# Exps ahead of the safety verdict, a bound in halves, k copies from GpSimd, and halved expert results

## The chip, the cores and the metric

One core of a Trainium2 chip runs the whole kernel. The metric is the device time of one execution in microseconds; the time before is 372.62, the median of three runs (371.12 to 372.86).

## The reference, cut to what matters

An attention block and a mixture-of-experts block, each followed by a layer norm, on x of 2 x 1024 x 128 in float32:

```python
q, k, v = (x @ Wq.T, x @ Wk.T, x @ Wv.T)               # 16 heads of 8
attn = softmax(einsum('bhsd,bhtd->bhst', q, k) * 128**-0.5) + rel_bias
out = layernorm(einsum('bhst,bhtd->bhsd', attn, v)) * gamma + beta
x = layernorm(x + out)
vals, idx = top_k(x @ Wr.T, 2); w = softmax(vals)      # 8 experts
sort_idx = argsort(idx.reshape(-1)); rev = sort_idx // 2
chunks = x[rev].reshape(8, 512, 128)                   # 8 equal chunks
eo = einsum('ecf,efd->ecd', gelu(einsum('ecd,edf->ecf', chunks, W1)), W2)
x = layernorm(x + zeros.at[rev].add(eo * w))
```

## The kernel before, in words

All five engines run programs written out by hand, and order between them is kept by semaphores. An engine works through its queue in program order, so that a wait holds up everything behind it on that engine.

**Start.** TensorE projects x to q and k (L703) into eight PSUM banks: `SLOTS[0]` to `SLOTS[3]` are the tile `s4` (first sequence: q low, q high, k low, k high halves of the tokens), and `LATE` are `bank` and `s2` (second sequence). So that the scores can run in bf16, each float32 operand is split in three bf16 parts, the top one by a cast on ScalarE, the middle and low ones from what is left (`resid`, L1046 on VectorE; `part[1]`, L618 on ScalarE; `part[2]`, L1049 on VectorE). The function `spread` (L351) then issues DMAs that lay these parts out in `q_all` and `k_all`, six for each half of an operand: three of the top part, two of the middle and one of the low. All twelve for the low halves of the first sequence are issued on SP (L380 to L393), followed by the high half of k (six), the zeroing of `maxima`, `toep`, and the high half of q. TensorE's first score group waits for six copies of q low and six of k low.

**Safety verdict.** Softmax is computed without subtracting a row's maximum, which is right as long as no score can be too large. VectorE reduces |q| and |k| over the tokens in four reductions of 1024 columns (`greatest`, L1052), takes the maximum (L1066) and the product `bound` (L1067); TensorE turns it (L886), VectorE sums by head (L1069) and compares with a limit (L1072), which gives `is_safe` and the semaphore `safe_known`. ScalarE, TensorE and VectorE each read `is_safe` and branch: if it is 0, row maxima are computed and the scores done again. With the given data the branch is not entered. ScalarE's first exp stands behind that branch.

**Attention.** The work is a list of 512 score tiles; two of them, 1024 columns, make a group, for which `score_group` (L719) issues the score matmuls and ScalarE one exp (L656) from PSUM to `probs`. There are 256 groups and three PSUM buffers. TensorE's loop (L916) over groups g waits for exp g (`probs_ready`), issues the scores of group g + 3, then the value products (`value_chunk`, L741) of chunks whose probabilities are there, and then other work (`behind`, L844). In unit 0 this other work includes turning the values: v comes in four slots of four chunks; the first is copied by ScalarE (L628) and the second by VectorE (L1077), both behind `v_copied`; the rest goes in quarters (L1131). `bank_is_free(0)` (L825) makes the first value product wait for the copies of both first slots. VectorE reaches its copy only after the verdict, the split of k's high half (L1082 to L1084) and its own branch.

**Routing.** After the last attention unit the router's logits, the top two experts and each token's rank are computed, and the rows are scattered to `by_rank`. TensorE issues matmuls with no use for their result (`keep_clock_up`, L693) where it would idle: 5, 5, then others before the experts.

**Experts.** Eight chunks of 512 rows, in four tiles of 128 (`BLOCK`). For each chunk TensorE turns the gathered rows (L944, read out by VectorE's `copy_rows`), multiplies by W1 (L953), ScalarE applies gelu (L679), TensorE multiplies by W2 (L958) into `SLOTS[4 + c % 2]`, VectorE weighs the four tiles (`weigh_y`, L1396) and GpSimd scatters them to `by_slot`, one indirect DMA for a tile (L580). `chunk_done` (TensorE to VectorE) and `y_ready` (VectorE to GpSimd) count chunks, except in the last, where they count tiles. GpSimd does `take_meta(c + 1)` (L572, L573), which also issues a further gather, ahead of the scatters of chunk c.

**End.** When all scatters have landed, SP issues four loads of `by_slot` (L440), while TensorE runs 12 matmuls of `keep_clock_up` and then sums each token's two rows (L1028); VectorE and GpSimd take statistics, ScalarE normalises (L684) and SP stores.

## Time and profile before

| | us |
|---|---|
| median of three runs | 372.62 |
| profiled execution, its own time | 374.44 |
| its span, first to last instruction | 372.7 |
| PE busy | 339.5 |
| ACT busy | 271.5 |
| DVE busy | 133.4 |
| POOL busy | 111.6 |
| mean granted TensorE clock | 0.96 of full speed |

Times within the profile are microseconds from the start of the span. PE is TensorE, ACT ScalarE, DVE VectorE, POOL GpSimd, SP the engine that issues most DMAs; `q` behind an engine's name is its sequencer. L12 is line 12 of the kernel before. Tiles are named without their number, so `s` is `s4` or `s2`. A matmul of float32 operands leaves two records in the profile. A row that merges several instructions has the start of the first and the time to the end of the last.

### The profile page before, as it was taken

Reading aid. Unit: us, or ns where it says so; the run is one execution under the profiler, and the core shown is the slowest. Engines: PE = TensorE matmul, PEld = TensorE weight load, DVE = VectorE, ACT = ScalarE, POOL = GpSimd, SP = SyncE. Lnnn points to the kernel's source line nnn. Section 1 sums busy time; section 2 is a strip of 40 time slices with the busy share of each in tenths; the row PEclk is TensorE's granted clock in tenths of the full one; section 3 lists DMA queues with packets and bytes.
Section 4 is the critical chain, followed back from the end, with each engine's and each line's share of the span. In section 5 each row is a group of like instructions: output and inputs, shape, how many; then the busy total and the mean of one; then the engine's idle time right before and its main releaser. Section 6 shows DMA issues by size and latency. Waiting matters only on the chain.

```text
span 372.7 us, 6792 instructions
## 1 busy us (share of the span) xinstructions
PE 339.5 (91%) x2746; PEld 133.6 (36%) x2749; DVE 133.4 (36%) x495; ACT 271.5 (73%) x327; POOL 111.6 (30%) x146
## 2 busy tenths in 40 slices
PE   7779999999999999999999999997599999998590
PEld 4322222222232222122223343342234677685240
DVE  4850215447734224413201751543621121322042
ACT  2579999999999999999999999996123422312014
POOL 9100260001500440200260207204264176557422
PEclk9989999999999999999999999999659999999786
DMA  4768529920270014200010001000004233331243
GB/s 138 202 187 204 128 103 378 387 79 2 62 194 6 21 38 130 75 0 3 7 52 2 2 2 45 16 3 30 1 30 146 88 123 127 132 106 43 91 169 113
DMA packets 21629, 34.15 MB, mean 92 GB/s; under 512 B 2685, under 2 KB 15484, under 8 KB 21468
## 3 DMA queue, kind: packets, MB, share of 16 engines
q1 hardware_dynamic: 15980, 16.64, 15.4%
q0 software_dynamic: 5184, 16.34, 12.8%
q10 hardware_dynamic: 432, 0.72, 0.6%
q8 instruction: 22, 0.36, 0.4%
q14 instruction: 11, 0.09, 0.1%
HBM read 13.12 MB, written 14.27 MB: 73 GB/s over the span
## 4 chain that ended last, share of the span: by engine, by line
ACT 48%; PE 36%; DVE 6%; DMA 3%; issue 3%; POOL 2%; DVEq 0%; ACTq 0%; POOLq 0%
ACT probs L656 46%; PE bank L747 9%; PE s L953 7%; PE s L958 7%; PE s L736 5%; PE bank L695 1%; DVE qk_max L1053 1%; DMA xt_sb<-in_x_t 1%; PE bank L778 1%; POOL by_rank L549 1%; DVE stats L1189 1%; PE s L703 1%; PE bank L944 1%; POOL by_slot L580 1%; DMA xg<-by_rank,slot_row 1%
## 5 line engine op out<-in xcount | busy, mean ns | idle before, releaser
L656 ACT ACTIVATE probs<-s 128x1024 f32<-128x1024 f32 x256 | 236.1, 1172 | 3.9 <-PE s L736 2.2
L747 PE MATMUL bank<-probs,v_aug 128*16 128x512 f32 (+1 forms) x1280 | 135.8, 514 | 1.3 <-DVE v_aug L1077 0.8
L549 POOL DMA_INDIRECT by_rank<-pay,row_idx x32 | 31.2, 976 | 82.2 <-DVE pay L1281 73.9
L679 ACT ACTIVATE probs<-s 128x512 f32<-128x512 f32 x32 | 19.1, 597 | 45.3 <-PE s L953 45.3
L736 PE MATMUL s<-q_all,toep 64*128 64x256 bf16 (+1 forms) x384 | 45.9, 311 | 2.7 <-ACT probs L656 0.2
L736 PE MATMUL s<-q_all,k_all 64*128 64x512 bf16 x256 | 41.1, 386 | 1.9 <-ACT probs L656 1.3
L747 PEld LDWEIGHTS bank<-probs,v_aug 128*16 128x16 f32 x1280 | 24.5, 95 | 48.7 <-issue 40.7
L580 POOL DMA_INDIRECT by_slot<-xt_sb,meta_to x32 | 30.8, 963 | 23.5 <-DVE xt_sb L1396 13.6
L527 POOL TENSOR_TENSOR rstd<-var_eps,expo 128x4 f32<-128x4 f32 (+1 forms) x10 | 9.0, 899 | 82.9 <-DVE var_eps L1195 82.9
L958 PE MATMUL s<-w_g,probs 128*128 128x128 f32 x256 | 29.8, 275 | 0.8 <-ACT probs L679 0.8
L736 PEld LDWEIGHTS s<-q_all,toep 64*128 64x128 bf16 x384 | 13.2, 94 | 47.6 <-ACT probs L656 37.8
L958 PEld LDWEIGHTS s<-w_g,probs 128*128 128x128 f32 x256 | 29.1, 192 | 1.6 <-issue 1.6
L953 PE MATMUL s<-xt_sb,w_g 128*128 128x512 f32 x64 | 28.9, 594 | 0.4 <-DVE xt_sb L1393 0.4
L736 PEld LDWEIGHTS s<-q_all,k_all 64*128 64x128 bf16 x256 | 8.7, 94 | 40.2 <-ACT probs L656 35.6
L1174 DVE RECIPROCAL rden<-bank 128x16 f32<-128x16 f32 (+1 forms) x20 | 4.7, 237 | 48.3 <-PE bank L765 48.3
L684 ACT ACTIVATE pay<-s,shift,rstd 128x128 f32<-128x128 f32 x14 | 5.2, 458 | 23.0 <-DVE shift L1428 22.8
L1396 DVE TENSOR_SCALAR xt_sb<-s,meta_w 128x128 f32<-128x128 f32 x32 | 9.3, 345 | 26.3 <-PE s L958 26.3
L1168 DVE COPY out_t<-bank 128x512 f32<-128x512 f32 (+1 forms) x20 | 11.6, 580 | 18.7 <-PE bank L747 18.3
L1393 DVE COPY xt_sb<-bank 128x512 f32<-128x512 f32 x8 | 5.5, 692 | 29.4 <-PE bank L944 29.4
L953 PEld LDWEIGHTS s<-xt_sb,w_g 128*128 128x128 f32 x64 | 11.6, 190 | 12.4 <-issue 12.4
L695 PE MATMUL s<-q_all,ones_bf 128*128 128x512 bf16 x34 | 11.5, 489 | 3.1 <-DVE var_eps L1195 2.4
L765 PE MATMUL bank<-ident,out_t 128*128 128x128 f32 x64 | 11.4, 290 | 0.6 <-DVE out_t L1168 0.6
(194 smaller groups left out, 280.3 us busy)
## 6 DMA issues: line engine op xcount, KB each, us to landing
by_rank<-xg POOLq DMA_DIRECT2D x1, 8580.0 KB, 27.5
w_g<-in_w SPq DMA_DIRECT2D x16, 256.0 KB, 2.9
q_all<-part SPq DMA_DIRECT2D x24, 128.0 KB, 5.4
toep<-in_bias_toeplitz SPq DMA_DIRECT2D x1, 2048.0 KB, 11.6
v_aug<-by_slot SPq DMA_DIRECT2D x4, 512.0 KB, 5.4
k_all<-part SPq DMA_DIRECT2D x12, 128.0 KB, 2.4
toep<-part SPq DMA_DIRECT2D x12, 128.0 KB, 2.5
xb<-in_x_rows POOLq DMA_DIRECT2D x1, 1024.0 KB, 7.4
```

The lines of the kernel that those rows point to most:

```text
L549: pool.indirect_dma_start(out=by_rank, in_=pay[k][:, t, :], in_offset=None, out_offset=bass.IndirectOffsetOnAxis(ap=row_idx[:, k, t:t + 1] ...
L580: pool.indirect_dma_start(out=by_slot, in_=y_g[c % 2][:, t, :], in_offset=None, out_offset=bass.IndirectOffsetOnAxis(ap=meta_to[:, c, t:t ...
L656: nc.scalar.activation(probs[:, at:at + GROUP, :], GROUPS[g % BUFS], ACT.Exp, scale=SCALE).then_inc(probs_ready, 1)
L679: nc.scalar.activation(h_t[c % 2][:, f, :], SLOTS[f], ACT.Gelu).then_inc(gelu_done, 1)
L695: nc.tensor.matmul(slot, ones_bf[:], q_all[:, 0, LOW], start=True, stop=True)
L736: last = nc.tensor.matmul(GROUPS[g % BUFS][:, j, i * nt * P:(i + 1) * nt * P], k_set[b][rows, pair, c * P:(c + 1) * P], q_all[rows, pair, ...
L747: last = nc.tensor.matmul(bank[OW * hh:OW * hh + VW, u % 2, 0:nt * P], v_aug[:, b * KC + c, h * VW:(h + 1) * VW], probs[:, at, i * nt * P: ...
L765: last = nc.tensor.transpose(bank[:, i, st * P:(st + 1) * P], out_t[i][:, st * P:(st + 1) * P], ident[:])
L953: nc.tensor.matmul(SLOTS[f], w1_g[c % 2][:, f * P:(f + 1) * P], xg_t[c % 2], start=True, stop=True).then_inc(hidden_ready, 1)
L958: last = nc.tensor.matmul(slot[:, t * P:(t + 1) * P], h_t[c % 2][:, f, t * P:(t + 1) * P], w2_g[c % 2][:, f, :], start=(f == 0), stop=(f = ...
L1168: nc.vector.tensor_copy(out_t[i][:, 0:nt * P], bank[:, i, 0:nt * P]).then_inc(out_copied, 1)
L1396: return nc.vector.tensor_scalar(y_g[c % 2][:, t, :], slot[:, t * P:(t + 1) * P], meta_w[:, c, t:t + 1], None, ALU.mult)
```

## The change

The bound is reduced in eight halves of 512 columns rather than four of 1024, each as soon as its half is there, and the maximum is taken over the eight at once. TensorE issues score groups 0 and 1 ahead of the turning of the bound, once `s4` has been read (`s4_read`), and ScalarE takes their exps before it waits for the verdict, into `probs`; if the verdict were bad they would be taken again. The two signals that TensorE's loop waits for (`probs_ready`) are given after the branch. The first value slot gets a semaphore of its own (`first_v_copied`), and the second slot's copy is waited for at chunk 1 rather than chunk 0. The two middle copies and the low one of k's low half are issued by GpSimd, under `k_low_loaded`. Chunks 5 and 6 of the experts report, are weighed and are scattered by halves (`piece`), the second half in another PSUM bank (`result_slot`). Two `keep_clock_up` counts fall, from 5 to 3 and from 12 to 10. The core of the diff, with declarations of semaphores left out:

```diff
@@ -112,7 +112,7 @@
-qk_max = sb("qk_max", [P, B, 2])
+qk_max = sb("qk_max", [P, 2, 4])
 qk_top = sb("qk_top", [P, 2])
@@ -328,6 +333,22 @@
+HALVED = NE - 3
+def piece(c, t):
+    if c < HALVED:
+        return c + 1
+    if c < NE - 1:
+        return HALVED + 2 * (c - HALVED) + t // 2 + 1
+    return HALVED + 2 * (NE - 1 - HALVED) + t + 1
+def result_slot(c, t):
+    if c == NE - 1:
+        return LAST_SLOTS[t]
+    return bank[:, (c + 1) % 2, :] if c >= HALVED and t >= 2 else SLOTS[4 + c % 2]
 Q00, Q01, K00, K01 = range(4)
@@ -385,12 +406,8 @@
     spread(sp, 0, 0, 1, LOW, q_loaded[0][0])
-    sp.wait_ge(mid_ready, 2)
-    spread(sp, 0, 1, 1, LOW, k_loaded[0][0])
     sp.wait_ge(low_ready, 1)
     spread(sp, 0, 0, 2, LOW, q_loaded[0][0])
-    sp.wait_ge(low_ready, 2)
-    spread(sp, 0, 1, 2, LOW, k_loaded[0][0])
     sp.wait_ge(top_ready, 3)
@@ -430,7 +447,7 @@
         if c >= 2:
-            sp.wait_ge(chunk_done, c - 1)
+            sp.wait_ge(chunk_done, piece(c - 2, BLOCK - 1))
         sp.dma_start(w2_g[c % 2], w2[c].rearrange("(c f) d -> f c d", f=P)).then_inc(w2_loaded[c % 2], 16)
@@ -502,6 +519,13 @@
+    pool.wait_ge(k_filled, 1)
+    pool.wait_ge(mid_ready, 2)
+    spread(pool, 0, 1, 1, LOW, k_low_loaded)
+    pool.wait_ge(low_ready, 2)
+    spread(pool, 0, 1, 2, LOW, k_low_loaded)
@@ -587,13 +611,11 @@
             take_meta(c + 1)
-            pool.wait_ge(y_ready, c + 1)
-            settle(pool)
-            scatter(c, range(BLOCK))
-    for t in range(BLOCK):
-        pool.wait_ge(y_ready, NE + t)
-        settle(pool)
-        scatter(NE - 1, [t])
+        for t in range(BLOCK):
+            if t == 0 or piece(c, t) > piece(c, t - 1):
+                pool.wait_ge(y_ready, piece(c, t))
+                settle(pool)
+            scatter(c, [t])
@@ -625,8 +647,17 @@
     act.wait_ge(v_ready, 1)
-    nc.scalar.copy(v_slots(0), bank[:, 0, :].rearrange("p (c h d) -> p c h d", c=4, d=D)).then_inc(v_copied, 1)
+    nc.scalar.copy(v_slots(0), bank[:, 0, :].rearrange("p (c h d) -> p c h d", c=4, d=D)).then_inc(first_v_copied, 1)
+    def exps(g):
+        at = STARTS[g] % RING
+        return nc.scalar.activation(probs[:, at:at + GROUP, :], GROUPS[g % BUFS], ACT.Exp, scale=SCALE)
+    for g in range(2):
+        act.wait_ge(scores_ready, g + 1)
+        exps(g).then_inc(tried, 1)
+    act.wait_ge(tried, 2)
     act.wait_ge(safe_known, 1)
@@ -640,6 +671,10 @@
         act.wait_ge(redone, 1)
+        for g in range(2):
+            exps(g).then_inc(tried_again, 1)
+        act.wait_ge(tried_again, 2)
+    act.sem_inc(probs_ready, 2)
     act.sem_inc(maxima_known, 1)
@@ -647,14 +682,12 @@
-    for g in range(NGROUPS):
+    for g in range(2, NGROUPS):
         u, c, j = TILES[STARTS[g]]
...
             weigh(u // ITER_UNITS - 1)
-        at = STARTS[g] % RING
         act.wait_ge(scores_ready, g + 1)
-        nc.scalar.activation(probs[:, at:at + GROUP, :], GROUPS[g % BUFS], ACT.Exp, scale=SCALE
-                             ).then_inc(probs_ready, 1)
+        exps(g).then_inc(probs_ready, 1)
@@ -724,7 +757,9 @@
                 if first % KC == 0:
-                    pe.wait_ge(k_loaded[b][0], 96)
+                    if b == 0:
+                        pe.wait_ge(k_low_loaded, 48)
+                    pe.wait_ge(k_loaded[b][0], 96 if b else 48)
             if first % KC == 0 and grp == 0 and c == KC // 2 and tile == 0:
@@ -825,9 +860,9 @@
         if u == 0:
-            pe.wait_ge(v_copied, 2)
+            pe.wait_ge(first_v_copied, 1)
         elif u == 1:
-            pe.wait_ge(v_copied, 6)
+            pe.wait_ge(v_copied, 5)
         else:
@@ -850,8 +885,7 @@
         if u == 0 and c % 2 == 1:
-            if c > 1:
-                pe.wait_ge(v_copied, c // 2 + 2)
+            pe.wait_ge(v_copied, c // 2 + 1)
             turn_values(bank[:, 1, :], 2 + c // 4, range(c // 2 % 2 * 2, c // 2 % 2 * 2 + 2))
@@ -881,16 +915,18 @@
     turn_values(bank[:, 0, :], 0)
+    pe.wait_ge(s4_read, 1)
+    score_group(0).then_inc(scores_ready, 1)
+    score_group(1).then_inc(scores_ready, 1)
     pe.wait_ge(const_step, CONST_STEPS)
...
     nc.tensor.matmul(s2[0:1, 0, 0:P], bound[:], ident[:], start=True, stop=True).then_inc(bound_turned, 1)
-    score_group(0).then_inc(scores_ready, 1)
-    score_group(1).then_inc(scores_ready, 1)
     turn_values(bank[:, 1, :], 1)
...
     with pe.If(pe.value_load(is_safe[:]) == 0):
+        pe.wait_ge(tried, 2)
         for b in range(B):
@@ -931,7 +967,7 @@
     pe.wait_ge(logits_read, ITERS)
-    keep_clock_up(5)
+    keep_clock_up(3)
     route_ranks(LAST)
@@ -990,10 +1026,14 @@
         if c >= 2:
-            pe.wait_ge(y_ready, c - 1)
+            pe.wait_ge(y_ready, piece(c - 2, BLOCK - 1))
+        if c >= HALVED:
+            pe.wait_ge(xg_copied, c + 2)
         for t in range(BLOCK):
-            last = second_product(c, SLOTS[4 + c % 2], t)
-        last.then_inc(chunk_done, 1)
+            last = second_product(c, result_slot(c, t), t)
+            if t == BLOCK - 1 or piece(c, t + 1) > piece(c, t):
+                last.then_inc(chunk_done, 1)
@@ -1007,16 +1047,16 @@
         if t == 2:
-            pe.wait_ge(y_ready, NE - 1)
+            pe.wait_ge(y_ready, piece(NE - 2, 0))
         second_product(NE - 1, LAST_SLOTS[t], t).then_inc(chunk_done, 1)
-    pe.wait_ge(y_ready, NE - 1 + BLOCK)
+    pe.wait_ge(y_ready, piece(NE - 1, BLOCK - 1))
     for at, n, _ in SUMS:
...
         pe.wait_ge(slots_sent[i], NE // 2 * BLOCK * 16)
-    keep_clock_up(12, SLOTS[7])
+    keep_clock_up(10, SLOTS[7])
     for q in range(4):
@@ -1049,21 +1089,25 @@
-    def greatest(b, t, held):
-        return nc.vector.tensor_reduce(qk_max[:, b, t:t + 1], held.rearrange("p c s -> p (c s)"), AX_X, ALU.max,
-                                       apply_absolute_value=True)
+    def greatest(t, i, held):
+        return nc.vector.tensor_reduce(qk_max[:, t, i:i + 1], held, AX_X, ALU.max, apply_absolute_value=True)
+    greatest(0, 0, SLOTS[Q00])
+    greatest(1, 0, SLOTS[K00])
     dve.wait_ge(top_ready, 3)
+    greatest(1, 1, SLOTS[K01])
     dve.wait_ge(raw_copied, 2)
-    greatest(0, 0, s4[:, 0:2, :])
-    greatest(0, 1, s4[:, 2:4, :])
-    dve.wait_ge(raw_copied, 4)
-    greatest(1, 0, bank[:]).then_inc(bank_read, 1)
-    dve.wait_ge(raw_copied, 6)
-    own(greatest(1, 1, s2[:]))
+    greatest(0, 1, SLOTS[Q01]).then_inc(s4_read, 1)
+    for n in range(4):
+        dve.wait_ge(raw_copied, 3 + n)
+        ins = greatest(n // 2, 2 + n % 2, LATE[n])
+        if n == 1:
+            ins.then_inc(bank_read, 1)
+    own(ins)
     dve.wait_ge(bank_read, 1)
-    own(nc.vector.tensor_tensor(qk_top[:], qk_max[:, 0, :], qk_max[:, 1, :], ALU.max))
+    dve.wait_ge(s4_read, 1)
+    own(nc.vector.tensor_reduce(qk_top[:], qk_max[:], AX_X, ALU.max))
     nc.vector.tensor_tensor(bound[:], qk_top[:, 0:1], qk_top[:, 1:2], ALU.mult).then_inc(bound_ready, 1)
@@ -1131,7 +1175,8 @@
                               ).then_inc(v_copied, 1)
-    dve.wait_ge(v_copied, 6)
+    dve.wait_ge(v_copied, 5)
+    dve.wait_ge(first_v_copied, 1)
@@ -1339,9 +1384,10 @@
             op, half = SPLITS[u]
+            dve.wait_ge(k_low_loaded, 48)
             for i in range(2):
                 dve.wait_ge(q_loaded[0][i], 96)
-                dve.wait_ge(k_loaded[0][i], 96)
+                dve.wait_ge(k_loaded[0][i], 96 if i else 48)
             split(raw[2 + 2 * op + half], op, (LOW, HIGH)[half])
@@ -1392,9 +1438,9 @@
-    def weigh_y(c, slot, t):
-        return nc.vector.tensor_scalar(y_g[c % 2][:, t, :], slot[:, t * P:(t + 1) * P], meta_w[:, c, t:t + 1],
-                                       None, ALU.mult)
+    def weigh_y(c, t):
+        return nc.vector.tensor_scalar(y_g[c % 2][:, t, :], result_slot(c, t)[:, t * P:(t + 1) * P],
+                                       meta_w[:, c, t:t + 1], None, ALU.mult)
@@ -1402,16 +1448,14 @@
         dve.wait_ge(meta_taken, c + 1)
-        dve.wait_ge(chunk_done, c + 1)
         if c >= 2:
             dve.wait_ge(slots_sent[c % 2], c // 2 * BLOCK * 16)
-        if c + 1 < NE:
-            for t in range(BLOCK):
-                ins = weigh_y(c, SLOTS[4 + c % 2], t)
-            ins.then_inc(y_ready, 1)
-    for t in range(BLOCK):
-        dve.wait_ge(chunk_done, NE + t)
-        weigh_y(NE - 1, LAST_SLOTS[t], t).then_inc(y_ready, 1)
+        for t in range(BLOCK):
+            if t == 0 or piece(c, t) > piece(c, t - 1):
+                dve.wait_ge(chunk_done, piece(c, t))
+            ins = weigh_y(c, t)
+            if t == BLOCK - 1 or piece(c, t + 1) > piece(c, t):
+                ins.then_inc(y_ready, 1)
```

## Rows read from the trace of the kernel before

**Rows 1.** The page's part 4, the chain that ended last, share of the span by engine.
```profile
ACT 48%; PE 36%; DVE 6%; DMA 3%; issue 3%; POOL 2%; DVEq 0%; ACTq 0%; POOLq 0%
```

**Rows 2.** Timeline of ACT, 0 to 42: start, us, operation, xcount, [idle before <-releaser].
```profile
17.04 0.58 ACT L628 COPY v_aug<-bank 128x512 f32<-128x512 f32 x1 [2.53 <-PE bank L757]
19.30 4.69 ACT L656 ACTIVATE probs<-s 128x1024 f32<-128x1024 f32 x5 [1.67 <-DVE is_safe L1072]
24.96 1.94 ACT L656 ACTIVATE probs<-s 128x1024 f32<-128x1024 f32 x2 [0.98 <-PE s L736]
27.49 14.82 ACT L656 ACTIVATE probs<-s 128x1024 f32<-128x1024 f32 x16 [0.59 <-PE s L736]
```

**Rows 3.** Chain of waits, 0 to 45: start us, us, what.
```profile
12.30 4.63 DVE qk_max L1053 x4
...
17.15 0.17 DVE bound L1067
...
18.38 0.14 DVE is_safe L1072
...
19.62 0.70 DVE part L1084
...
21.73 0.70 DVE v_aug L1077
```

**Rows 4.** Timeline of PE, 0 to 42.
```profile
15.85 1.16 PE L757 MATMUL bank<-wqkv_sb,xt_sb 128*128 128x128 f32 x8 [1.96 <-DVE qk_max L1053]
...
17.77 0.61 PE L736 MATMUL s<-q_all,k_all 64*128 64x512 bf16 x4
...
22.47 1.91 PE L747 MATMUL bank<-probs,v_aug 128*16 128x512 f32 x8 [0.79 <-DVE v_aug L1077]
```

**Rows 5.** Timeline of POOL, 295 to 373.
```profile
333.71 0.97 POOL L580 DMA_INDIRECT by_slot<-xt_sb,meta_to  x1 [1.99 <-DVE xt_sb L1396]
...
339.76 0.98 POOL L580 DMA_INDIRECT by_slot<-xt_sb,meta_to  x1 [0.97 <-POOL meta_w L573]
...
348.63 0.96 POOL L580 DMA_INDIRECT by_slot<-xt_sb,meta_to  x1 [0.30 <-issue]
```

**Rows 6.** Timeline of DVE, 0 to 42.
```profile
10.00 1.46 DVE L1049 TENSOR_TENSOR part<-resid,part 128x512 bf16<-128x512 f32 x2
```

**Rows 7.** Timeline of SP's DMA queue, 12 to 20 and 20 to 23.
```profile
13.02 1.25 SPq L356 DMA_DIRECT2D k_all<-part  x2
...
20.39 2.28 SPq L356 DMA_DIRECT2D k_all<-part  x3
```

**Rows 8.** DMAs into k_all and q_all, 0 to 40 (first and second line).
```profile
DMA to landing us min/median/max: 2.4/2.4/3.0
...
DMA to landing us min/median/max: 2.4/5.4/9.0
```

**Rows 9.** Timeline of POOL, 0 to 42.
```profile
10.15 0.53 POOL L501 MEMSET xg<- 128x520 f32 x1
37.56 0.78 POOL L506 DMA_DIRECT2D gamma_bc<-in_gamma  x1 [26.89 <-DMA q_all<-part]
```

**Rows 10.** DMA issues, 0 to 60: xcount, KB each, median us to landing.
```profile
gamma_bc<-in_gamma POOLq DMA_DIRECT2D x1, 64.0 KB, 3.3
```

**Rows 11.** Windows of PE: stretch, us, busy (xcount), granted clock, DMA share, GB/s.
```profile
22.00:23.00 1.00, 0.53 (x4) 0.61 0.42 111
...
356.00:357.00 1.00, 1.00 (x3) 0.63 1.01 410
```

**Rows 12.** Timeline of PE, 255 to 296.
```profile
267.32 0.18 PE L816 MATMUL bank<-carry_bf,ones_bf 128*128 128x8 bf16 x1 [0.55 <-DVE mask L1262]
```

**Rows 13.** Timeline of PE, 295 to 373.
```profile
351.38 4.90 PE L695 MATMUL bank<-q_all,ones_bf 128*128 128x512 bf16 x11 [3.94 <-DMA by_slot<-xt_sb,meta_to]
```

**Rows 14.** Timeline of SP's DMA queue, 295 to 373, and the landing of its loads.
```profile
350.94 1.75 SPq L440 DMA_DIRECT2D v_aug<-by_slot  x4
...
DMA to landing us min/median/max: 4.0/5.4/6.6
```

5 lines of the change are left out of this document (added).

## The prediction

> **What bounds the kernel now.** I read the chain of waits for the whole span first: ScalarE holds 48% of it, TensorE 36% [rows 1]. Then ScalarE's own timeline at the start, which shows with what: the first exp (L656) starts at 19.30, follows a wait for `is_safe`, and from 27.49 sixteen exps run with no idle, (14.82 - 1.02) / 15 = 0.92 us apart [rows 2]. So the attention stage is paced by ScalarE, and an exp that starts earlier at its head moves everything behind it, as long as TensorE keeps up. Next, the chain of waits in the first 22 us: it passes the four reductions over |q|, |k|, the bound, the verdict, then VectorE's split and its branch, and the copy of v at 21.73 [rows 3], for which the first value products wait until 22.47 [rows 4]. Last, GpSimd's and TensorE's timelines at the end of the experts: the last scatter starts at 348.63, and only after it can the final loads go [rows 5].
>
> **Start: verdict.** The reductions started at 12.30, when the fourth copy was there; the two operands that they need first are ready when VectorE's L1049 pair ends at 10.00 + 1.46 = 11.46 [rows 6]. Four reductions of 1024 took 4.63, 1.16 each [rows 3]. Eight of 512 take no less than that, and no more than eight 512-wide operations of 0.70 (L1084's duration), 5.6; I take 4.9, near the lower end, as a row is the same work in two pieces. They end at 16.4 instead of 16.93, the sixth (which frees `bank`) at 15.1 instead of about 15.80. `bound` then is ready at 16.4 + 0.39 = 16.8 (17.32 before) and the verdict at 18.52 - 0.5 = 18.0.
>
> **Start: the first copies.** SP loses three issues of 0.62 each [rows 7], so its q copies end one pair earlier: the last starts at 13.02 and lands 2.4 later [rows 8], at 15.4. The k copies of the middle and low parts move to GpSimd, which is past its last memset at 10.68 [rows 9] and has nothing behind them before its next wait, which in the trace lasts 26.9 us. Its issues take 0.78 in the nearest row; three from 10.8 on start the last at 12.4, and with that copy's 3.3 to landing [rows 10] it is there at 15.7. The price of a GpSimd copy from SBUF to SBUF isn't in the trace: from SP's 2.4 to 9.0, the longest that a q copy took. I take 3.3, as 64 KB from the same queue is the nearest.
>
> **Start: the exps.** TensorE turns the first values at 15.1 (15.85 before) and is done 1.16 later, 16.3 [rows 4]; ScalarE copies them, 0.58 [rows 2], to 16.9. TensorE's first two score groups follow at 16.1, 0.61 for both [rows 4], so exp 0 starts at 16.9 and exp 1 at 17.8, ending 18.85. Behind these scores stands the matmul of `bound`, at 16.8: no delay. The branch now comes after exp 1: verdict to first exp took 19.30 - 18.52 = 0.78 before, so exp 2 starts at 18.85 + 0.78 = 19.6, against 19.30 + 2 x 0.92 = 21.14. **1.5 us.** Bounds: 0.6 less if the branch costs what VectorE's did (L1084's end at 20.32 to 21.73, 1.4 [rows 3]), 0.7 more if it were free.
>
> Before, two idles followed, 0.98 and 0.59 [rows 2], both behind the value products that came late. Now chunk 0 needs only ScalarE's copy, so these products go right after two score groups at 20.2 and take 1.91 at most [rows 4]; the group for exp 5 is out by 22.5, where its turn is 19.6 + 3 x 0.92 = 22.4. The 1.91 is at half clock: the granted clock is 0.61 in 22 to 23 [rows 11], after TensorE had been idle between score groups. If it falls again a part of the two idles comes back. **Next late are the high-half k copies**: SP issues them after VectorE's split, 20.39 to 22.67, landing up to 3.0 after [rows 7, 8], the last at some 25.0; half a microsecond earlier now, 24.5. TensorE would want them at about 23.9 (before: after 27). It waits there some 0.6. So of the 1.57 about 1.0 goes. **Start in all: 2.5 us earlier**; 1.5 if both idles return, 3.1 if neither does. SP's later copies (`toep` and the high half of q) have the same order and come no later; VectorE's extra wait on `k_low_loaded` in the later splits is long satisfied.
>
> **Route stage.** Of five keep-clock matmuls two go. TensorE was idle 0.55 before the ranks, until VectorE's mask [rows 12]: they lie beside VectorE's work, zero. If the clock were lower for it, only five matmuls of 8 columns would feel it.
>
> **End: halves.** GpSimd was free at 333.71 - 1.99 = 331.72 but waited for all four tiles of chunk 5. Its first half is now weighed about 1.8 us earlier. Between `meta_w` and the next scatter stood 0.97 when the results had long been there, as ahead of chunk 6 at 339.76 [rows 5]. So chunk 5's scatters start at 332.7, **1.0 us earlier**, and the rest follows, one every (348.63 - 339.76) / 7 = 1.27: chunk 6's and chunk 7's results are there before their turn: of these eight scatters none waits for VectorE in the trace, the last has only the queue's own 0.30 ahead of it. The waits between halves are satisfied on arrival, and scatters of the last chunk, which have them already, have the same 0.30 gap. The second halves go into `bank`, which VectorE read out with `copy_rows` before; TensorE's new wait there is met. Bounds 0.6 to 1.2.
>
> **End: keep-clock.** Twelve matmuls after the last scatter's landing become ten. Eleven of them take 4.90 [rows 13], 0.44 each: 0.9 fewer. The first load lands 4.0 after its issue at 350.94, 354.9, before the twelve are over at 356.28, so real sums can start sooner [rows 14]. But the clock comes up only in 356 to 357, where its mean is 0.63 [rows 11]; sums that start earlier run their first microsecond at the low level, so half of the 0.9 is gained: **0.4 us**. Bounds: 0; and 1.5 if the clock, with TensorE idle 1 us less, is up sooner.
>
> **Sum.** 2.5 + 1.0 + 0.4 = 3.9 us. The profiled execution took 374.44 (span 372.70 and 1.74 around it), which gives 370.5; the median of the runs, 372.62, lies 1.82 under it, so 368.7.
>
> **Rivals.**
> 1. *Given back*: TensorE becomes the bound behind the first units, ScalarE's head start turns into idle between exps, and only 0.3 of the start and the end's 1.4 stay: 370.9. For it: TensorE holds 36% of the chain, too. Against: the sixteen exps without idle.
> 2. *Clock stays up*: in 22 to 25 and at the end TensorE's idle stretches are shorter, the granted clock doesn't fall, start 3.1 + end 1.0 + 1.5: 367.0. For it: the first fall comes just as TensorE resumes. Against: the idle before stays over 1 us.
> 3. *Slower, the GpSimd copies land late*: TensorE takes its queue in order, so the matmul of `bound`, the verdict and all behind stand after the first scores. With landing L, exp 2 starts at L + 3.4. At 9.0 after issue, L = 21.4, exp 2 at 24.8, 3.7 after 21.14; less the end's 1.4, the time is 374.9. It decides from L = 19.1 on, 6.7 after issue. For it: q copies took 9.0 when a larger transfer ran beside them. Against: SP's took 2.4 in these very microseconds. The same L comes out if GpSimd can't write its descriptors until the reductions are over: 16.4 + 2 x 0.78 + 3.3 = 21.3. The Trainium skill, SBUF — State Buffer, "Who interferes with whom", has such a lock between VectorE and GpSimd, but holds `tensor_reduce` exempt and names `copy` and `cast` instead; by that rule the copies would land on time, and VectorE has none of those two in this stretch. No row of before shows GpSimd issuing beside a reduction.
> 4. *Does nothing*: the first exp still waits for the verdict since the scores come no sooner, and the end is bound by something else: 372.6. Against: each of the waits named above is in the rows.
>
> **Chances.** Forecast 0.70, rival 1 0.14, rival 2 0.09, rival 3 0.05, rival 4 0.02. A measurement of this kernel tells 0.5%, 1.9 us, from no change. Forecast and rival 2 are beyond it: faster 0.79; rivals 1 and 4 lie within: 0.16; rival 3 is slower: 0.05. The forecast's own bounds are 3.1 + 1.2 + 1.5 = 5.8 (366.8) and 0.9 + 0.6 + 0 = 1.5 (371.1), where 0.9 is the lower start with the dearer branch; the range takes these and rivals 1 and 2 in: 366.8 to 371.2.
>
> **What would show it.** Right: exp 0 at about 16.9, exp 2 at 19.6, the first value products near 20.2, the exp that was at 27.49 at about 25.0; k copies on GpSimd landing by 16; chunk 5's first scatter at 330.2 (332.7 - 2.5), the last load issued 3.5 earlier. Wrong: a TensorE wait on a k copy ahead of the first scores that lasts beyond 17; exps spaced by idle in the first units; scatters that still wait for VectorE; a clock at the end that is up later than 10 dummies and the first sums.

## The result, and the profile after

The median fell from 372.74 us (371.12 to 374.50, 8 runs) to 370.07 us (369.05 to 370.43, 8 runs): ratio 0.9925, 95% interval 0.9902 to 0.9949, 2.67 us. The forecast was 368.7, 3.9 less. The profiled execution took 370.29 (span 368.55, mean granted clock 0.974 instead of 0.960), 4.15 less than before's profiled one, where the sum said 3.9. So the profiled pair agrees with the sum and the medians agree less: 370.07 lies nearer to the 370.9 of rival 1 than to the forecast. Both facts need explaining, for the terms inside the sum did not come out as written.

To compare kernels I divide each span at two events: the start of the twelfth exp, and the start of GpSimd's last scatter. In before the twelfth exp is at 27.49 + 4 x 0.92 = 31.17 [rows 2], the last scatter at 348.63 [rows 5].

| us | start to twelfth exp | to last scatter | to the span's end |
|---|---|---|---|
| before | 31.17 | 317.46 | 24.07 |
| after | 29.12 | 316.63 | 22.80 |
| gained | 2.05 | 0.83 | 1.27 |
| forecast | 2.5 | 1.0 | 0.4 |

The middle column holds the rest of the attention stage, and with it rival 1, the head start given back. The exps of before and of after (durations in ns: least, median, most; then the first and last start, in us):

```profile
L656 ACT ACTIVATE probs<-s x256: 1018/1138/1577, 19.3 to 256.4; 128x1024 f32<-128x1024 f32 x128
L654 ACT ACTIVATE probs<-s x256: 1017/1137/1572, 17.7 to 254.4; 128x1024 f32<-128x1024 f32 x128
```

From the twelfth exp to the last it is 225.3 in both, and 225.2 or 225.3 in the profile of every kernel below. So all that the start gains reaches the end of the attention stage; nothing is given back there.

**The start.** VectorE's timeline of after (start and duration of a group, then engine, line, operation, out<-in and count; in brackets the idle time before it and what ended it):

```profile
11.29 2.48 DVE L1093 TENSOR_REDUCE qk_max<-s 128x1 f32<-128x512 f32 x4
...
14.88 1.28 DVE L1093 TENSOR_REDUCE qk_max<-s 128x1 f32<-128x512 f32 x2
...
16.39 0.16 DVE L1111 TENSOR_TENSOR bound<-qk_top 128x1 f32<-128x1 f32 x1
...
18.73 0.14 DVE L1116 TENSOR_SCALAR is_safe<-bound_max 1x1 int32<-1x1 f32 x1
```

The eight reductions end at 14.88 + 1.28 = 16.16 and `bound` is ready at 16.55, where 16.8 was forecast. The verdict, though, comes at 18.87: later than the forecast's 18.0, and later than before's 18.52. TensorE's timeline of after has the reason:

```profile
11.92 1.88 PE L736 MATMUL s<-xt_sb,wqkv_sb 128*128 128x512 f32 x4
15.02 1.16 PE L792 MATMUL bank<-wqkv_sb,xt_sb 128*128 128x128 f32 x8 [1.22 <-DVE qk_max L1093]
17.27 0.61 PE L771 MATMUL s<-q_all,k_all 64*128 64x512 bf16 x4 [1.09 <-DMA q_all<-part]
17.81 0.38 PE L923 MATMUL s<-ident,bound 128*1 128x128 f32 x2
...
20.93 1.05 PE L782 MATMUL bank<-probs,v_aug 128*16 128x512 f32 x8
```

The first scores start at 17.27, not 16.1, released by the last q copy, and the matmul of `bound` stands behind them in TensorE's queue: 1.26 us after its operand was ready. This is the mechanism of rival 3, at a small price. The DMA issues between 11 and 13.5 in after (queue, count, KB each, median us from issue to landing):

```profile
k_all<-part POOLq DMA_DIRECT2D x3, 128.0 KB, 3.7
q_all<-part SPq DMA_DIRECT2D x3, 128.0 KB, 4.2
```

Before, SP's k copies landed 2.4 after their issue, q's 2.4 for the first ones [rows 8]. Now both queues take 3.7 and 4.2. The last q copy was issued at 12.99 and landed at 17.18, where the prediction had 13.02 and 15.4. GpSimd began to issue at 11.32, not 10.8, and the last of its copies landed at 16.61, not 15.7. ScalarE's timeline shows what is left of the gain:

```profile
17.70 1.94 ACT L654 ACTIVATE probs<-s 128x1024 f32<-128x1024 f32 x2 [0.90 <-PE s L771]
20.48 8.41 ACT L654 ACTIVATE probs<-s 128x1024 f32<-128x1024 f32 x9 [0.85 <-ACT probs L654]
29.12 11.13 ACT L654 ACTIVATE probs<-s 128x1024 f32<-128x1024 f32 x12 [0.22 <-PE s L771]
```

Exp 0 starts at 17.70 (forecast 16.9), exp 2 at 20.48 (19.6), with 0.85 between exps 1 and 2 for the branch (0.78). Exps 0 to 2 are 0.8 to 0.9 late. Then the two idles of before, 0.98 and 0.59 [rows 2], are nearly gone: 0.22 is left of them. The value products at 20.93 take 1.05 for the eight matmuls that took 1.91 [rows 4]. The reason is in the granted clock of three stretches of after (length in us; TensorE's busy time and matmuls; its granted clock; DMA share; GB/s):

```profile
22.00:23.00 1.00, 0.82 (x8) 1.00 0.77 195
349.00:350.00 1.00, 1.00 (x6) 1.00 0.78 172
356.00:357.00 1.00, 0.57 (x2) 1.00 0.00 0
```

The granted clock is 1.00 at 22 to 23, where before had 0.61 [rows 11]: it did not fall after the score groups. The other two lines are of the end, below. The wait for the high half of k is there too:

```profile
25.22 0.39 PE L771 MATMUL s<-q_all,k_all 64*128 64x512 bf16 x2 [0.41 <-ACT probs L654]
```

This is score group 8, the first to need the high half, 0.41 late where 0.6 was forecast. The view names an exp, but the one that the group needs (exp 5) had ended at 24.26. The last high-half copy was issued at 21.96 and landed at 25.08 (forecast 24.5; 24.48 before), for SP issues it behind VectorE's split, which now follows a later verdict.

**The experts' end.** GpSimd's timeline of after: the first scatters of chunks 5 and 6, and the last scatter.

```profile
330.64 0.98 POOL L604 DMA_INDIRECT by_slot<-xt_sb,meta_to  x1 [1.29 <-DVE xt_sb L1442]
...
336.89 0.98 POOL L604 DMA_INDIRECT by_slot<-xt_sb,meta_to  x1 [1.15 <-issue]
...
345.75 0.96 POOL L604 DMA_INDIRECT by_slot<-xt_sb,meta_to  x1 [0.30 <-issue]
```

These answer to 333.71 with 1.99 of idle, 339.76 with 0.97, and 348.63 [rows 5]. Chunk 5's wait for VectorE shrinks to 1.29 where I put 0.97; chunk 6 now also shows 1.15. **The final sums:**

```profile
348.32 2.10 PE L728 MATMUL bank<-q_all,ones_bf 128*128 128x512 bf16 x9 [2.93 <-DMA by_slot<-xt_sb,meta_to]
352.14 3.70 PE L1068 MATMUL s<-v_aug,ident 128*128 128x512 f32 x8 [1.72 <-DMA v_aug<-by_slot]
```

Ten dummy matmuls in all, 2.10 us for the nine recorded, where eleven took 4.90 [rows 13]. They start 2.57 after the last scatter, end at 350.42, and the sums then wait 1.72 for the load, for which the dummies used to be the later of the two. The clock of after is 1.00 at 349 to 350 and at 356 to 357, above, where before had only come up to 0.63 [rows 11]. Before's just ahead of its dummies, in the same kind of view:

```profile
350.00:351.00 1.00, 0.00 (x0) 0.50 0.20 66
```

It stood at 0.50, the 1.2 GHz level, with TensorE idle behind the last scatter, and stayed there while the dummies ran. After's clock stayed at the 2.4 GHz level in that place. So the end gained 1.27 and not 0.4.

### The profile page after: what moved, and what is told of

Its sections match the earlier page's. It is cut to its first block, busy times and chain, and to the rows that moved or that the text cites. A ratio compares the mean times of both kernels' runs of the same rounds, so it can differ in the third digit from the quotient of the medians.

```text
span 368.5 us, 6793 instructions
## 1 busy us (share of the span) xinstructions
PE 334.5 (91%) x2742; PEld 132.3 (36%) x2745; DVE 134.0 (36%) x499; ACT 271.6 (74%) x327; POOL 113.2 (31%) x149
## 3 DMA queue, kind: packets, MB, share of 16 engines
q1 hardware_dynamic: 15548, 16.24, 15.1%
## 4 chain that ended last, share of the span: by engine, by line
ACT 50%; PE 34%; DMA 5%; DVE 4%; issue 2%; POOL 2%; SPq 1%; ACTq 0%; DVEq 0%; POOLq 0%
ACT probs L654 49%; PE bank L782 8%; PE s L989 8%; PE s L994 7%; PE s L771 5%; SPq L377 1%; DMA q_all<-part 1%; DMA wqkv_sb<-in_w_qkv_t 1%; DMA v_aug<-by_slot 1%; PE bank L813 1%; DVE stats L1234 1%; POOL by_rank L573 1%; PE bank L980 1%; PE bank L994 1%; DMA xg<-by_rank,slot_row 1%
## 5 line engine op out<-in xcount | busy, mean ns | idle before, releaser
L604 POOL DMA_INDIRECT by_slot<-xt_sb,meta_to x32 | 30.8, 964 | 22.6 <-DVE xt_sb L1442 12.8
L994 PE MATMUL s<-w_g,probs 128*128 128x128 f32 x224 | 26.4, 275 | 0.8 <-ACT probs L712 0.8
L994 PEld LDWEIGHTS s<-w_g,probs 128*128 128x128 f32 x224 | 25.6, 192 | 1.6 <-issue 1.6
L1442 DVE TENSOR_SCALAR xt_sb<-s,meta_w 128x128 f32<-128x128 f32 x28 | 8.3, 345 | 23.7 <-PE s L994 23.7
L728 PE MATMUL s<-q_all,ones_bf 128*128 128x512 bf16 x32 | 10.0, 458 | 2.9 <-DVE var_eps L1240 2.2
## 6 DMA issues: line engine op xcount, KB each, us to landing
toep<-in_bias_toeplitz SPq DMA_DIRECT2D x1, 2048.0 KB, 10.3
```

Of the source, the lines that this page charges most:

```text
L604: pool.indirect_dma_start(out=by_slot, in_=y_g[c % 2][:, t, :], in_offset=None, out_offset=bass.IndirectOffsetOnAxis(ap=meta_to[:, c, t:t ...
L728: nc.tensor.matmul(slot, ones_bf[:], q_all[:, 0, LOW], start=True, stop=True)
L994: last = nc.tensor.matmul(slot[:, t * P:(t + 1) * P], h_t[c % 2][:, f, t * P:(t + 1) * P], w2_g[c % 2][:, f, :], start=(f == 0), stop=(f = ...
```

## The experiments

Two accounts stood against each other: that each part acts through the waits named in the prediction, and that much of what one profile shows is a clock that falls in some executions and not in others. Each run below has one profile. In each expectation A is the theory held at that point and B its rival. Twelve kernels ran; medians below are each with its own runs of before on the same chip, and the ratio has a 95% interval.

| kernel | edit | median | ratio |
|---|---|---|---|
| e1_tail_halves | before + halves only | 371.63 | 0.9967 (0.9931 to 1.0002) |
| e2_start_only | the change without its end | 371.73 | 0.9979 (0.9942 to 1.0015) |
| e3_keep_clock | before + 10 and 3 dummies | 374.11 | 1.0015 (0.9979 to 1.0050) |
| e4_copies_on_sp | change, k copies on SP | 370.10 | 0.9934 (0.9898 to 0.9970) |
| e6_branch_under_exp | change, `bound` first, branch early | 369.31 | 0.9878 (0.9842 to 0.9914) |
| e7_hold_high | change, SP holds high k | 370.14 | 0.9900 (0.9868 to 0.9932) |
| e8_fill_start | before + dummies at the start | 372.12 | 0.9959 (0.9926 to 0.9993) |
| e9_fill_end | before + dummies at the end | 370.65 | 0.9943 (0.9910 to 0.9976) |
| e10_bridge | before + longer warm-up | 371.09 | 0.9963 (0.9938 to 0.9988) |
| e11_change_again | the change, unaltered | 370.24 | 0.9925 (0.9899 to 0.9950) |
| e12_all | change + e6, e7, e9, e10 | 369.31 | 0.9911 (0.9878 to 0.9944) |
| e13_all_on_sp | e12, k copies on SP | 369.80 | 0.9906 (0.9875 to 0.9936) |

### The parts alone

**e1_tail_halves.** Before with all hunks that `HALVED`, `piece` and `result_slot` touch, and nothing of the start or the dummies.

```diff
+        HALVED = NE - 3
...
-                    pool.wait_ge(y_ready, c + 1)
-                    settle(pool)
-                    scatter(c, range(BLOCK))
+                for t in range(BLOCK):
+                    if t == 0 or piece(c, t) > piece(c, t - 1):
+                        pool.wait_ge(y_ready, piece(c, t))
+                        settle(pool)
+                    scatter(c, [t])
```

> Before, with only the two halved chunks (12 and 5 keep-clock matmuls kept). Theory A (the scatters follow GpSimd): chunk 5's first scatter starts 0.7 to 1.0 us sooner against the products of the same chunk, the last loads 0.8 sooner, and the time falls by 0.8 us, ratio 0.998. Rival B (the size of the gain at the end hangs on the clock, not on the scatters): where the granted clock is still 1.0 when the last matmuls start, the end is 1.5 to 2.2 us shorter than in a profile where it fell; where it falls, 0.8 only. Rival C: the second bank costs TensorE a wait and nothing is gained, ratio 1.000.

GpSimd's timeline of this run:

```profile
330.37 0.98 POOL L596 DMA_INDIRECT by_slot<-xt_sb,meta_to  x1 [0.97 <-DVE xt_sb L1414]
...
345.30 0.95 POOL L596 DMA_INDIRECT by_slot<-xt_sb,meta_to  x1 [0.30 <-issue]
```

Chunk 5's idle is 0.97, exactly the gap ahead of chunk 6 in before, and from the twelfth exp to the last scatter it takes 316.74, 0.72 less than before. The profiles of the other kernels without halves have 317.44 to 318.15 for this stretch, those with them 316.00 to 316.66. The halves work as predicted, at 0.7 or more; by the runs, 371.63 with an interval that reaches 1.0002, they can't be told from nothing. Unasked, this execution showed something else. Its start, without any edit there, and its exps:

```profile
5.07 3.67 PE L717 MATMUL s<-xt_sb,wqkv_sb 128*128 128x512 f32 x8 [1.27 <-DMA xt_sb<-in_x_t]
```

```profile
18.13 6.52 ACT L670 ACTIVATE probs<-s 128x1024 f32<-128x1024 f32 x7 [1.35 <-PE s L750]
24.88 15.74 ACT L670 ACTIVATE probs<-s 128x1024 f32<-128x1024 f32 x17 [0.22 <-PE s L750]
```

The first projections run eight in 3.67, where before has 5.44 and the slowest of the profiles below 6.35; the last four start at 10.30 instead of 12.01 in before, the first exp is at 18.13 and the twelfth at 28.56. That is 2.6 ahead of before's and 0.6 ahead of the change's, with before's own order of work. TensorE in 5 to 9, in before and then in this run (columns as in the view of three stretches above):

```profile
5.00:9.00 4.00, 3.98 (x5) 1.00 0.30 116
5.00:9.00 4.00, 3.93 (x9) 1.00 0.44 151
```

Nine matmul records against five in the same busy time: the same matmuls run at about half the rate in before. The granted clock can't be read there: in the kept traces its record begins at 8.57 in before and at 3.99 in e1, and the view gives 1.00 for what is not recorded. But the two go together. In the profiles in which the record begins at 3.7 to 5.0 the last four projections start at 10.05 to 10.30; where it begins at 8.4 to 10.3 they start at 11.92 to 12.79. Below, "early" and "late" mean these two kinds. The profiles of before and of the change are both late. So one profile of a start is worth little here by itself: between executions of the same instructions it moves by more than the change does.

**e2_start_only.** The change with `HALVED = NE - 1` (nothing halved) and 12 and 5 dummies.

```diff
-        HALVED = NE - 3
+        HALVED = NE - 1
...
-            keep_clock_up(10, SLOTS[7])
+            keep_clock_up(12, SLOTS[7])
```

> The change without its end: HALVED = NE - 1 and 12 and 5 keep-clock matmuls. Theory A: exp 2 at 20.5, the twelfth exp at 29.1 instead of 31.2, so 2.05 us come from the start; ratio 0.9945, and the clock stays at 1.0 in 20 to 26. Rival B: the clock fell in 22 to 25 in the one profile of before only, other executions of before lack the fall, and the start is worth about 1.3 us, ratio 0.9965.

Median 371.73, 1.2 less than before's, or 0.8 by the ratio; the interval holds A's 0.9945, B's 0.9965 and 1, so it decides nothing. Its profiled execution had the early projections too (10.27), scores at 16.24 and the twelfth exp at 27.92. A stretch of 2.69 without work ahead of chunk 5's scatter, put down to issue, stays unexplained.

**e3_keep_clock.** Before with only the dummy counts changed.

```diff
-            keep_clock_up(12, SLOTS[7])
+            keep_clock_up(10, SLOTS[7])
...
-            keep_clock_up(5)
+            keep_clock_up(3)
```

> Before with 10 instead of 12 and 3 instead of 5 keep-clock matmuls, nothing else. Theory A: two matmuls of 0.21 to 0.44 us less ahead of the last sums, but the loads land 4.0 after issue; with the clock at full level the ten take 2.1 us and the sums wait for the load either way: 0; with the clock low 0.4 less. Ratio 0.999 to 1.000. Rival B: fewer matmuls leave the clock low for longer and the sums run slower, ratio 1.001 to 1.002.

Nothing measurable, 1.0015. In its profile the dummies still ran slowly and the end took 23.65, 0.42 less than before: just the term as predicted. So two dummies fewer do not explain the 1.27 of the change's profile; what is left is a clock that had not fallen, which e9 tests.

### The copies and the verdict

**e4_copies_on_sp.** The change, with the two k copy steps back in SP's order.

```diff
+            sp.wait_ge(mid_ready, 2)
+            spread(sp, 0, 1, 1, LOW, k_low_loaded)
             sp.wait_ge(low_ready, 1)
             spread(sp, 0, 0, 2, LOW, q_loaded[0][0])
+            sp.wait_ge(low_ready, 2)
+            spread(sp, 0, 1, 2, LOW, k_low_loaded)
...
-            spread(pool, 0, 1, 1, LOW, k_low_loaded)
-            spread(pool, 0, 1, 2, LOW, k_low_loaded)
```

> The change with the three k copies back on SP, in the order of before. Theory A (the copies share the 16 DMA engines, so GpSimd's issues only delay the q copies, 2.4 to 4.2 us each): each copy takes 2.4 to land again, the last is there at 17.4, the first scores at 17.3 to 17.5 against 17.27, and the time is that of the change within 0.3 us, ratio to before 0.9925. Rival B (moving them was worth what was forecast, 1.1 to 1.7 us): first scores at 18.5 or later, ratio 0.996.

Its DMA issues between 11 and 15, and TensorE's first scores:

```profile
k_all<-part SPq DMA_DIRECT2D x4, 128.0 KB, 2.4
q_all<-part SPq DMA_DIRECT2D x3, 128.0 KB, 2.5
```

```profile
17.67 0.61 PE L770 MATMUL s<-q_all,k_all 64*128 64x512 bf16 x4 [1.43 <-DMA k_all<-part]
```

From one queue every copy lands 2.4 to 2.5 after its issue, but the last, of k, is issued at 14.89, behind three more issues, and lands at 17.42. Scores come at 17.67 instead of 17.27, the twelfth exp at 29.31 instead of 29.12, and the median is the change's. Moving the issues to GpSimd saved issue time and lost it again in landing. The Trainium skill, DMA: Bandwidth & Descriptors, "Issuing engines are not separate DMA queues", says that transfers started by different engines run on the same 16 DMA engines and interleave, so that a second issuer saves only issue time. The trace agrees: with two issuers the last copy was issued 1.90 sooner and landed only 0.24 sooner.

**e6_branch_under_exp.** The change, with the matmul of `bound` ahead of the first scores, and ScalarE reading the verdict while its exp 1 runs.

```diff
-            pe.wait_ge(s4_read, 1)
-            score_group(0).then_inc(scores_ready, 1)
-            score_group(1).then_inc(scores_ready, 1)
             pe.wait_ge(const_step, CONST_STEPS)
             pe.wait_ge(bound_ready, 1)
             nc.tensor.matmul(s2[0:1, 0, 0:P], bound[:], ident[:], ...
+            pe.wait_ge(s4_read, 1)
+            score_group(0).then_inc(scores_ready, 1)
+            score_group(1).then_inc(scores_ready, 1)
...
-            act.wait_ge(tried, 2)
             act.wait_ge(safe_known, 1)
             with act.If(act.value_load(is_safe[:]) == 0):
+                act.wait_ge(tried, 2)
...
+            act.wait_ge(tried, 2)
             act.sem_inc(probs_ready, 2)
```

> The change with the bound's matmul ahead of score groups 0 and 1 again, and ScalarE reading the verdict before it waits for its two exps, so that the branch lies under exp 1. Theory A (the 0.85 between exps 1 and 2 is drain, register load and branch of ScalarE in a row): the verdict is known at about 17.9 instead of 18.87, exp 2 follows exp 1 within 0.15 us, 0.7 to 0.8 us are gained at exp 2, and 0.5 or more of it stays at the end of attention. Rival B (TensorE's high k copies or its own queue then limit the first unit): exp 2 comes sooner, but the idle returns within the next eight exps and the time is that of the change within 0.2 us.

```profile
17.54 1.94 ACT L654 ACTIVATE probs<-s 128x1024 f32<-128x1024 f32 x2 [0.75 <-PE s L772]
19.67 25.82 ACT L654 ACTIVATE probs<-s 128x1024 f32<-128x1024 f32 x28 [0.19 <-ACT probs L654]
```

Above, ScalarE's timeline of this run: the 0.85 between exps 1 and 2 is 0.19. The twelfth exp is at 27.90, 1.22 ahead of the change's, in an execution whose projections were 0.87 later (12.79). The median, 369.31 from 4 runs only, is 0.8 below the change's, and the two intervals overlap. The run has both edits, so what each is worth by itself isn't shown.

**e7_hold_high.** The change alone; SP holds the high half of k back until q is there.

```diff
+            sp.wait_ge(q_loaded[0][0], 96)
             sp.wait_ge(top_ready, 3)
             spread(sp, 0, 1, 0, HIGH, k_loaded[0][1])
```

> The change with SP holding its six high-half k copies until all q copies have landed. Theory A (the q copies are slow because GpSimd's three copies share the DMA engines with them, from 11.3 to 13.2): the last q copy still takes 3.9 to 4.2 us to land and first scores stay at 17.2 to 17.3. Rival B (the high copies behind them do it): it lands after 2.4 to 3.0, first scores at 16.1 to 16.4, and the time falls by up to 0.9 us unless the high copies are late for score group 8.

```profile
q_all<-part SPq DMA_DIRECT2D x3, 128.0 KB, 3.9
```

The row is of the DMA issues between 11 and 13.5. The q copies still take 3.9 with nothing of SP's behind them, and took 2.5 in e4 with nothing of GpSimd's beside them: it is GpSimd's copies that slow them. The scores came at 16.88 and the twelfth exp at 28.53, 0.59 ahead of the change's profile; the median, 370.14, is the change's.

### The clock

**e8_fill_start.** Before, with 2 and 3 dummy matmuls between the score groups of the first unit, and the first copy of v counted by a semaphore of its own so that they can write the bank.

```diff
                     score_group(g + BUFS).then_inc(scores_ready, 1)
+                if g < 2:
+                    if g == 0:
+                        pe.wait_ge(first_v_copied, 1)
+                    keep_clock_up(2 + g, bank[:, 0, :])
```

> Before, with two and three matmuls without use between TensorE's score groups 3, 4 and 5, where it idled, and nothing else of the change (the first value slot's semaphore split only to allow it). Theory A (in some executions of before the clock falls to 1.2 GHz at 22.4 because TensorE is idle between score groups): the fall is gone from the profile, the first value products take 1.05 instead of 1.91, the idle of 0.98 and 0.59 at exps 5 and 7 falls to 0.3 to 0.9 in all, and the median falls by 0.5 to 0.9 us. Rival B (the clock at the start plays no part in the time, since ScalarE paces this stage): same median as before, ratio 1.000.

TensorE's and ScalarE's timelines:

```profile
21.58 0.82 PE L696 MATMUL bank<-q_all,ones_bf 128*128 128x512 bf16 x3
22.43 1.05 PE L748 MATMUL bank<-probs,v_aug 128*16 128x512 f32 x8
```

```profile
19.27 6.52 ACT L657 ACTIVATE probs<-s 128x1024 f32<-128x1024 f32 x7 [1.67 <-DVE is_safe L1077]
26.01 19.43 ACT L657 ACTIVATE probs<-s 128x1024 f32<-128x1024 f32 x21 [0.22 <-PE s L737]
```

With no other change the value products take 1.05, one idle of 0.22 is left, and the twelfth exp is at 29.69, 1.48 ahead of before, though the first exp (19.27) is where it was (19.30). Of the change's 2.05 at the start, then, about 1.5 is a clock fall that did not happen, and 0.6 the exps ahead of the verdict (exp 2 at 20.48 instead of 21.12). The other late profiles fit: the clock falls at 22.2 and 22.6 in before and e3, and in none of the change, e4, e6 and e7. In the early ones it falls all the same, change or not, at 14.2 to 17.6.

**e9_fill_end.** Before, with 12 dummies ahead of the wait for the last scatter.

```diff
+            keep_clock_up(12, SLOTS[7])
             for i in range(2):
                 pe.wait_ge(slots_sent[i], NE // 2 * BLOCK * 16)
             keep_clock_up(12, SLOTS[7])
```

> Before, with 12 more matmuls without use ahead of the wait for the last scatters, where TensorE idled 3.9 us. Theory A (the clock at the end is worth more than what the halves save): the granted clock is 1.0 when the last scatters land, the twelve behind the wait take 2.6 instead of 4.9 us, the sums start when the load lands, 4.0 after its issue, and the end is 1.2 to 1.4 us shorter than in the profile of before; the median falls by 0.7 to 1.4. Rival B: the sums wait for the load anyway and the time is that of before within 0.2 us.

TensorE's timeline at the end, then ScalarE's at the start:

```profile
344.34 2.54 PE L695 MATMUL bank<-q_all,ones_bf 128*128 128x512 bf16 x11
347.85 2.75 PE L695 MATMUL bank<-q_all,ones_bf 128*128 128x512 bf16 x12 [0.97 <-DMA by_slot<-xt_sb,meta_to]
351.78 3.70 PE L1029 MATMUL s<-v_aug,ident 128*128 128x512 f32 x8 [1.18 <-DMA v_aug<-by_slot]
```

```profile
17.85 27.77 ACT L656 ACTIVATE probs<-s 128x1024 f32<-128x1024 f32 x30 [1.60 <-PE s L736]
```

Twelve dummies take 2.75 instead of 4.90 for eleven, the sums wait for the load, and the end takes 22.69: the change's 22.80. This one edit brings the median to 370.65 and the ratio to 0.9943, 2.1 us with an interval of 0.9 to 3.4. It can act only at the end, where its profile gained 1.38; more than that by the runs isn't explained. And in this execution, which has early projections (10.11) and before's order, thirty exps run with no idle from 17.85 on: the two idles of before's late execution are absent here, and e1's has one of 0.22.

The end of e8 shows that the change's profile proves less for the end than it seems. Nothing is edited there, yet:

```profile
349.94 4.22 PE L696 MATMUL bank<-q_all,ones_bf 128*128 128x512 bf16 x11 [3.78 <-DMA by_slot<-xt_sb,meta_to]
354.00 3.60 PE L1033 MATMUL s<-v_aug,ident 128*128 128x512 f32 x8
```

The clock fell at 350.3 but was up again at 353.7, before these sums, and the end took 22.94. In before it was down from 349.9 to 356.7. Over all fourteen profiles the end takes 22.68 to 23.13 where the clock did not fall there or was back after some 3 us, and 23.65 to 24.56 where it was down some 7 us: before, e3, e10, and e6, which is a variant of the change. The change and e4 have no fall; e7, and the change itself when run again as e11, have a short one. The three profiles with e9's fill (e9, e12, e13) have none.

**e10_bridge.** Before, with a warm-up that lasts until the input has arrived.

```diff
-            for _ in range(24):
+            for _ in range(34):
                 nc.tensor.matmul(bank[:, 1, 0:P], ...
```

> Before, with 34 instead of 24 warming matmuls at the very start, so that TensorE has no idle of 1.2 us ahead of the first projection; nothing else. Theory A (the time of before hangs on when the clock first rises: 4.0 in two executions of kernels with before's start, 8.5 to 10 in the others, where the projections end 1.7 us later): with the gap bridged the rise comes at 4 to 6 in nearly all executions, the last projection ends at 12.2 to 12.6 instead of 13.9, and the median falls by 1 to 2 us, to 371 or 372. Rival B (when the clock rises depends on nothing that the kernel does within these 5 us): the spread and the median stay those of before within 0.3 us. Rival C: the last of the extra matmuls hold up the first projection, 0.1 us slower.

```profile
11.14 1.88 PE L703 MATMUL s<-xt_sb,wqkv_sb 128*128 128x512 f32 x4
```

Last projections at 11.14, between the early and the late ones (TensorE's timeline above). The ratio makes 1.4, and the spread of its runs is 2.3 (370.61 to 372.94) beside 4.8 of before.

**e11_change_again.** The change, unaltered, beside e10, e12 and e13 on one chip.

> The change itself, unaltered, beside the others on the same chip, to see its spread and what its time splits in. If its gain over before is mostly a clock that doesn't fall, its executions lie within 1.5 to 2 us of each other where those of before cover 5, and the difference of the fastest executions is 0.8 to 1.3 us while that of the slowest is 4 to 5.

Against before with 23 runs (median 372.93, 370.61 to 375.42) it has 370.24 (369.48 to 371.25): the same ratio, 0.9925. The fastest executions differ by 1.1, the slowest by 4.2. Its profile is of an early execution:

```profile
10.05 1.88 PE L736 MATMUL s<-xt_sb,wqkv_sb 128*128 128x512 f32 x4
...
17.48 1.04 PE L771 MATMUL s<-q_all,k_all 64*128 64x512 bf16 x4 [3.17 <-DMA k_all<-part]
```

```profile
18.12 1.94 ACT L654 ACTIVATE probs<-s 128x1024 f32<-128x1024 f32 x2 [3.20 <-PE s L771]
21.33 8.36 ACT L654 ACTIVATE probs<-s 128x1024 f32<-128x1024 f32 x9 [1.27 <-PE s L771]
29.91 15.75 ACT L654 ACTIVATE probs<-s 128x1024 f32<-128x1024 f32 x17 [0.22 <-PE s L771]
```

Projections start at 10.05, but the scores wait 3.17 for a k copy and start at 17.48, no sooner than in the late execution above. GpSimd had its memsets until 11.2, issued at 11.50, and the last of its three copies landed 4.4 after its issue. The twelfth exp is at 29.91, where before's own order had 28.04 (e9) and 28.56 (e1) in early executions. This early execution's start is 1.3 to 1.9 us behind before's early ones; e2's, at 27.92, was not, with GpSimd issuing at 11.00. Part of the delay is the clock, which fell at 17.35, at the end of that wait; TensorE in 18 to 20:

```profile
18.00:20.00 2.00, 2.00 (x11) 0.50 0.00 0
```

**e12_all, e13_all_on_sp.** The change with `bound` first, the early branch, 34 warm-up matmuls and e9's fill; e12 also with e7's hold, e13 with the k copies on SP instead.

> The change with bound's matmul first, branch under exp 1, high k copies held, 34 warming matmuls, and 12 matmuls without use ahead of the last wait. Theory A (the pieces add where each was seen): the twelfth exp at 26.5 to 27.5, no low clock between the last scatter and the end of the span's sums, 20.4 us from the last load's issue to the end of the span; median 367.5 to 368.7. Rival B (ScalarE's head start is lost to TensorE in the first unit, and the clock at the start isn't governed by the bridge): 369.3, as with the branch alone.

> As e12_all, but with the three k copies back on SP in their old order and no hold on the high copies. Theory A (GpSimd's copies only slow all copies down, 2.4 to 4.4 us to land, and start no sooner than 11.0 when the clock rises early): every copy lands after 2.4, the first scores start at 16.3 to 17.5 according to the clock at the start, and the median is that of e12_all or up to 0.6 us lower, 368.7 to 369.3. Rival B (the GpSimd copies were worth it once the branch is hidden): median 369.8 or more.

```profile
350.05 3.70 PE L1069 MATMUL s<-v_aug,ident 128*128 128x512 f32 x8 [1.39 <-DMA v_aug<-by_slot]
```

The row is TensorE's sums in e13: clock up, and a wait for the load of 1.39. Its profiled execution took 368.19, with scores at 16.55, exp 2 at 19.39 and the twelfth exp at 27.75, where e12's was at 28.75; both had early projections (10.19 and 10.20). But e12's scores started at the same time, 16.58. TensorE in 16 to 22, in e12 and then in e13:

```profile
16.00:22.00 6.00, 5.42 (x26) 0.50 0.55 148
16.00:22.00 6.00, 5.46 (x30) 0.72 0.52 141
```

The clock was down in e12 for the whole stretch and in e13 for half of it, so the 1.0 between the two profiles is no measure of the copies. By the runs the two are not told apart (369.31 and 369.80, on two chips; 0.9911 and 0.9906), so where the k copies should go stays open. Both beat before clearly; against the change their medians are 0.9 and 0.4 lower and the intervals overlap.

## Why the prediction was right or wrong

**Right: the sign, the range, and the case against rivals 1, 3 and 4.** The median is nearer to rival 1's number than to the forecast, but its mechanism is absent: 225.3 from the twelfth exp to the last, in before and after. ScalarE paces the start, the first exps no longer wait for the verdict, the halves free the scatters of chunk 5, and the route stage's two dummies cost and gave nothing that can be seen.

**Wrong: the first copies.** The step took 3.3 for GpSimd's copies and kept 2.4 for SP's. Measured: 3.7 and 4.2. The bound from rows reached to 9.0, but it was applied to GpSimd's alone; GpSimd also began 0.5 later than assumed; what a second issuer does to the first one's transfers was not in the sum. Scores at 17.27 instead of 16.1 and exp 2 at 20.48 instead of 19.6 follow from it.

**Wrong: "behind these scores stands the matmul of `bound`: no delay".** It lost 1.26, and the verdict came 0.35 later than before instead of 0.5 sooner. It cost little, since ScalarE had two exps to run: 18.87 is still before exp 1 ends at 19.64, and only the branch of 0.85 stood on the path. e6 takes that away.

**Right in direction, partly by luck: the start.** 2.05 against 2.5. Of the 1.5 that exp 2 was to gain by order, 0.64 came. Of the two idles, 1.57 together, 1.0 was to go although the clock might fall again; 1.35 went, and e8 gets as much from the avoided fall alone. That half of rival 2 came true, and it made up for the late copies. The wait for the high half of k came, 0.41 for the 0.6 assumed.

**Mis-sized: halves** 0.83 against 1.0 (e1: 0.72 to the same event); within its bounds. The wait for VectorE did not go wholly, 1.29 being left for 0.97, and chunk 6's gap grew from 0.97 to 1.15.

**Wrong size: the end.** 1.27 against 0.4, near the bound of 1.5. e3 against e9 says why: fewer dummies with the clock down gives 0.42, the clock kept up gives 1.38. Rival 2's clock term, which I had at 0.09 for start and end together, holds for the profiled execution at both places. Whether the change keeps the clock up there isn't shown: e6's profile, a variant of it, has the long fall and an end of 24.56, and e8's has an end of 22.94 with nothing edited there. What kept it up in the change's profile, when TensorE had an idle of 2.93 there, was not isolated.

**Wrong: from one execution to the median.** The sum for the profiled pair was 3.9 and 4.15 came. The step that failed is the last: taking the full 3.9 off the median, with only the constant 1.82 between. Before's profiled execution lay 1.70 above the median of its 8 runs, the change's only 0.22 above its own; the difference, 1.48, is what 4.15 has over 2.67. The likely reason is that before's had a late start, a fall at 22 and a long fall at 350, and that other executions have not all three. This is argued from the profiles of other kernels, for before has one profile; it fits that in e11 the fastest executions of the two kernels differ by 1.1 and the slowest by 4.2. Of the measured 2.67, the parts alone give by their ratios e9 2.1 and e8 and e10 about 1.5 each; they do not add up, and their intervals are wide.

**Left open:** whether GpSimd's copies slow SP's by sharing the DMA engines or by the writing of their descriptors; e12 and e13 as above; and e2's stretch of 2.69.

## What to carry to other kernels

When the runs of a kernel spread by over 1%, take several profiles before pricing an edit, price each term for the executions in which it applies, and look first at where TensorE's idle is followed by work at the low clock: filling one such gap gave here 2.1 us (0.9 to 3.4) with one line, where a change of many hunks gave 2.8 (1.9 to 3.7), both by the ratio. A second engine that issues copies shortens issue, not landing; count the slower landing for the first engine's copies too. Try a small matmul whose operand is ready ahead of a wait on a transfer, and a branch under a running instruction: e6 did both at once, and its twelfth exp came 1.22 sooner.
